# Projections of the second dense attention: 192 channels cut 128 + 64 instead of 96 + 96, products of 64 rows issued in pairs, images overlapped, normalisation on GpSimd

### What does this kernel compute?

```python
t = t + _L3_attn_ref(_ln_t(t), L3_attn_Wq, L3_attn_Wk, L3_attn_Wv, ...)

q = (x @ Wq).reshape(B, N, H, D).transpose(0, 2, 1, 3)      # 12 heads of 16
k = (x @ Wk).reshape(B, N, H, D).transpose(0, 2, 1, 3)
v = (x @ Wv).reshape(B, N, H, D).transpose(0, 2, 1, 3)
attn = jnp.einsum('bhnd,bhmd->bhnm', q, k) * SCALE           # SCALE = 0.25
r_p_k = tvk[iv] + thk[ih]      # row 0 of both tables belongs to the first token
```

### What does the change do?

The call of project_heads for L3 is replaced by a new function, project_tokens. Blank lines are left out of the diff.

```diff
+def project_tokens(nc, X, VH, scr, cst, w):
+    NR = 8
+    ORDER = [("qk", n) for n in range(6)] + [("V", 0), ("V", 2)]
+    NEXT = [("turn", n) for n in range(3)]
+    LAST = [("V", 1), ("V", 3)]
+    READER = {("turn", 0): "scalar", ("turn", 1): "vector", ("turn", 2): "scalar",
+              ("qk", 0): "scalar", ("qk", 1): "vector", ("qk", 2): "scalar", ("qk", 3): "vector", ("qk", 4): "scalar", ("qk", 5): "scalar",
+              ("V", 0): "vector", ("V", 2): "scalar", ("V", 1): "vector", ("V", 3): "scalar"}
+    with Stage(nc, "L3A") as st:
+        ring = st.ps("ring", [P, NR, 512])
+        tok = st.sb("tok", [P, 4, 2 * C])
...
+        low = [st.sb(f"channels_low{i}", [P, HW]) for i in range(2)]
+        high = [st.sb(f"channels_high{i}", [P, 512]) for i in range(2)]
+        wl, wh = st.sb("w_low", [P, 2, 3 * C]), st.sb("w_high", [P, 3 * C])
+        qk = [st.sb(f"qk{i}", [P, 3, HW]) for i in range(2)]
...
+        uses = [(0,) + u for u in NEXT]
+        for b in range(B):
+            uses += [(b,) + u for u in ORDER]
+            if b + 1 < B:
+                uses += [(b + 1,) + u for u in NEXT]
+            uses += [(b,) + u for u in LAST]
+        index = {u: n for n, u in enumerate(uses)}
+        count = [sum(READER[v[1:]] == READER[u[1:]] for v in uses[:n + 1]) for n, u in enumerate(uses)]
+        def used(eng, b, kind, n):
+            eng.wait_ge(emptied[READER[kind, n]], count[index[b, kind, n]])
...
+        @block.sync
+        def _(sp):
+            for dst, src in ((wl[:, 0, :], w["Wqkv"][0:P, :]), (wl[:, 1, :], w["Wqkv"][64:C, :]), (wh[0:64, :], w["Wqkv"][P:C, :]), (wh[64:P, :], w["Wqkv"][0:64, :]),
+                             (first[:, 0:1], w["tvk0"]), (first[:, 1:2], w["thk0"]), (firstv[:, 0, :], w["tvv0"]), (firstv[:, 1, :], w["thv0"])):
+                sp.dma_start(dst, src).then_inc(s_w, 16)
+            def rows(x, b, h, n):
+                return x[b * NH + h:b * NH + h + n, :, :].rearrange("h r n -> (h r) n")
+            for b in range(B):
+                x, s = qk[b % 2], s_out[b % 2]
+                used(sp, b, "qk", 0)
+                used(sp, b, "qk", 1)
+                sp.sem_inc(s_spw, 1)
+                sp.dma_start(rows(scr["q"], b, 0, 8), x[:, 0, :]).then_inc(s, 16)
+                used(sp, b, "qk", 2)
+                used(sp, b, "qk", 3)
+                sp.sem_inc(s_spw, 1)
+                sp.dma_start(rows(scr["q"], b, 8, 4), x[0:64, 1, :]).then_inc(s, 16)
+                sp.wait_ge(s_fk, 2 * b + 2)
+                used(sp, b, "qk", 5)
+                sp.sem_inc(s_spw, 1)
+                sp.dma_start(rows(scr["k"], b, 0, 4), x[64:P, 1, :]).then_inc(s, 16)
+                sp.dma_start(rows(scr["k"], b, 4, 8), x[:, 2, :]).then_inc(s, 16)
...
+        @block.gpsimd
+        def _(pool):
+            nc.gpsimd.memset(scale[0:64, :], 0.25)
+            nc.gpsimd.memset(scale[64:P, :], 1.0).then_inc(s_sc, 1)
+            for b in range(1, B):
+                pool.wait_ge(s_rs, b + 1)
+                pool.wait_ge(filled, index[b - 1, "turn", 2] + 1)
+                pool.sem_inc(s_pw, 1)
+                for t in range(T):
+                    i = nc.gpsimd.tensor_scalar(tok[:, t % 4, t // 4 * C:(t // 4 + 1) * C], X[:, b * T + t, :], mv[b % 2][:, t, 0:1], rstd[b % 2][:, t:t + 1],
+                                                ALU.subtract, ALU.mult)
+                i.then_inc(s_tok, 1)
+        @block.tensor
+        def _(pe):
+            def bank(b, kind, n):
+                at = index[b, kind, n]
+                if at >= NR:
+                    used(pe, *uses[at - NR])
+                return ring[:, at % NR, :]
+            def turn(b):
+                pe.wait_ge(s_tok, b + 1)
+                for f in range(2):
+                    o = bank(b, "turn", f)
+                    for q in range(4):
+                        mm = nc.tensor.transpose(o[:, q * P:(q + 1) * P], tok[:, q, 2 * P * f:2 * P * f + P], cst["ident"][:, :])
+                    mm.then_inc(filled, 1)
+                o = bank(b, "turn", 2)
+                for q in range(4):
+                    mm = nc.tensor.transpose(o[:, q * P:(q + 1) * P], tok[:, q, P:2 * P], cst["ident"][:, :])
+                mm.then_inc(filled, 1)
+            def heads(b, ms):
+                outs = {(m, f): bank(b, "qk", 2 * m + f) for m in ms for f in range(2)}
+                for m in ms:
+                    for f in range(2):
+                        nc.tensor.matmul(outs[m, f], wl[:, f, m * P:(m + 1) * P], low[b % 2][:, f * 512:(f + 1) * 512],
+                                         start=True, stop=False, skip_group_check=True)
+                return outs
+            def heads_high(b, ms, outs):
+                for m in ms:
+                    for f in range(2):
+                        rows = slice(64 * f, 64 * f + 64)
+                        nc.tensor.matmul(outs[m, f], wh[rows, m * P:(m + 1) * P], high[b % 2][rows, :],
+                                         start=False, stop=True, skip_group_check=True).then_inc(filled, 1)
+            def values(b, j):
+                outs = [bank(b, "V", 2 * f + j) for f in range(2)]
+                for f in range(2):
+                    for q in range(2):
+                        t = 4 * f + 2 * j + q
+                        nc.tensor.matmul(outs[f][:, q * C:(q + 1) * C], low[b % 2][:, t * P:(t + 1) * P], wl[:, f, 2 * C:3 * C],
+                                         start=(q == 0), stop=False, skip_group_check=True)
+                return outs
+            def values_high(b, j, outs):
+                for q in range(2):
+                    for f in range(2):
+                        rows, at = slice(64 * f, 64 * f + 64), (2 * j + q) * P
+                        mm = nc.tensor.matmul(outs[f][:, q * C:(q + 1) * C], high[b % 2][rows, at:at + P], wh[rows, 2 * C:3 * C],
+                                              start=False, stop=True, skip_group_check=True)
+                        if q == 1:
+                            mm.then_inc(filled, 1)
+            pe.wait_ge(s_w, NW)
+            turn(0)
+            for b in range(B):
+                for n in range(3):
+                    used(pe, b, "turn", n)
+                outs = heads(b, (0, 1))
+                heads_high(b, (0, 1), outs)
+                outs = heads(b, (2,))
+                vals = values(b, 0)
+                heads_high(b, (2,), outs)
+                values_high(b, 0, vals)
+                if b + 1 < B:
+                    turn(b + 1)
+                vals = values(b, 1)
+                values_high(b, 1, vals)
+        @block.scalar
+        def _(act):
+            def std(b):
+                if b < B:
+                    act.wait_ge(s_var, b + 1)
+                    nc.scalar.activation(rstd[b % 2][:, :], rstd[b % 2][:, :], ACT.Sqrt).then_inc(s_std, 1)
...
+            act.wait_ge(s_sc, 1)
+            std(0)
+            turned(0)
+            std(1)
+            for b in range(B):
+                std(b + 2)
+                head_rows(b, 0)
+                head_rows(b, 2)
+                head_rows(b, 4)
+                head_rows(b, 5)
+                values(b, 2)
+                if b + 1 < B:
+                    turned(b + 1)
+                values(b, 3)
...
+            def stats(b):
+                if b < B:
+                    for t in range(T):
+                        W.bn_stats(st6[:, t, :], X[:, b * T + t, :]).then_inc(s_bn, 1)
+                    dve.wait_ge(s_bn, T * (b + 1))
+                    pos(dve, s_tok, b - 1)
+                    for t in range(T):
+                        i = W.bn_aggr(mv[b % 2][:, t, :], st6[:, t, :])
+                    i.then_inc(s_mv, 1)
+                    dve.wait_ge(s_mv, b + 1)
+                    W.tensor_scalar(rstd[b % 2][:, :], mv[b % 2][:, :, 1], LN_EPS, None, ALU.add).then_inc(s_var, 1)
+            def inverse(b):
+                if b < B:
+                    dve.wait_ge(s_std, b + 1)
+                    W.reciprocal(rstd[b % 2][:, :], rstd[b % 2][:, :]).then_inc(s_rs, 1)
...
+            stats(0)
+            inverse(0)
+            dve.wait_ge(s_rs, 1)
+            for t in range(T):
+                i = W.tensor_scalar(tok[:, t % 4, t // 4 * C:(t // 4 + 1) * C], X[:, t, :], mv[0][:, t, 0:1], rstd[0][:, t:t + 1], ALU.subtract, ALU.mult)
+            i.then_inc(s_tok, 1)
+            stats(1)
+            turned(0)
+            inverse(1)
+            dve.wait_ge(s_w, NW)
+            dve.wait_ge(s_sc, 1)
+            for b in range(B):
+                stats(b + 2)
+                head_rows(b, 1)
+                inverse(b + 2)
+                head_rows(b, 3)
+                first_key(b, 1, 64)
+                first_key(b, 2, 0)
+                values(b, 0)
+                first_value(b)
+                if b + 1 < B:
+                    turned(b + 1)
+                values(b, 1)
@@ -3427,7 +3719,7 @@
         scr["sumsL3"] = dram("scr_sumsL3", [HEADS, P, HW])
```

(7 more changed lines are left out.)

73 lines of the change are left out of this document (added).

### Where does the old version spend its time?

How to read it: one execution, slowest core, us unless ns; L and a number is a source line. 1 busy time by engine, 2 the same in 40 slices (tenths; PEclk the granted TensorE clock), 3 DMA queues, 4 the chain that set the end, 5 groups by cost and what they waited for, 6 DMA issues and landing times. The chain is left out here.

```text
span 6202.7 us, 126873 instructions
## 1 busy us (share of the span) xinstructions
PE 5537.1 (89%) x43980; PEld 3071.1 (50%) x43980; DVE 3363.8 (54%) x4908; ACT 2454.3 (40%) x3318; POOL 2574.7 (42%) x2473
## 2 busy tenths in 40 slices
PE   8569999999997798899689699999999978789996
PEld 6463333333335333779458233333333328778885
DVE  4237777777774697545553466666666634621112
ACT  2225555555552221333422355555555541122221
POOL 0036556555651396331301555555555530161032
PEclk9689999999999898999799899999999999789998
DMA  4863344434433422000026433333333347476675
GB/s 144 258 202 94 90 92 94 93 91 92 95 80 81 136 88 58 25 2 2 5 61 198 120 108 107 104 108 108 104 108 106 104 151 236 166 240 225 205 235 176
DMA packets 840068, 742.62 MB, mean 120 GB/s; under 512 B 514917, under 2 KB 722597, under 8 KB 828966
## 3 DMA queue, kind: packets, MB, share of 16 engines
q1 hardware_dynamic: 827302, 711.16, 39.5%
q0 software_dynamic: 12288, 25.18, 1.2%
HBM read 464.33 MB, written 278.00 MB: 120 GB/s over the span
## 5 line engine op out<-in xcount | busy, mean ns | idle before, releaser
L1186 DVE TENSOR_REDUCE L3B_nmax<-L3B_R 128x1 bf16<-128x1024 f32 x768 | 941.1, 1227 | 635.1 <-PE L3B_R L1080 635.1
L1186 DVE TENSOR_REDUCE L0B_nmax<-L0B_R 128x1 bf16<-128x1024 f32 x768 | 937.0, 1222 | 392.5 <-PE L0B_R L1080 378.5
L1172 ACT ACTIVATE L0B_PT<-L0B_R 128x1024 f32<-128x1024 f32 x768 | 786.6, 1025 | 671.7 <-PE L0B_R L1090 642.8
L1172 ACT ACTIVATE L3B_PT<-L3B_R 128x1024 f32<-128x1024 f32 x768 | 753.3, 1024 | 575.9 <-PE L3B_R L1090 575.9
L1090 PE MATMUL L0B_R<-L0B_QS,L0B_KS 64*128 64x512 bf16 (+1 forms) x6144 | 804.6, 382 | 45.8 <-issue 39.1
L1116 PE MATMUL L3B_O<-L3B_PT,L3B_VA 128*64 128x512 f32 x3072 | 743.6, 605 | 0.0
L1090 PE MATMUL L3B_R<-L3B_QS,L3B_KS 64*128 64x512 bf16 (+1 forms) x6144 | 730.8, 377 | 2.9 <-DMA L3B_QS<-scr_max 2.9
L1090 PEld LDWEIGHTS L0B_R<-L0B_QS,L0B_KS 64*128 64x128 bf16 (+1 forms) x6144 | 260.8, 94 | 511.1 <-issue 207.1
L1090 PEld LDWEIGHTS L3B_R<-L3B_QS,L3B_KS 64*128 64x128 bf16 (+1 forms) x6144 | 299.3, 94 | 329.7 <-ACT L3B_PT L1172 5.7
L1111 PE MATMUL L0B_O<-L0B_PT,L0B_VA 128*32 128x256 f32 x6144 | 422.1, 392 | 1.2 <-issue 1.0
L3236 ACT ACTIVATE L3F_hidden<-L3F_H,L3F_weights 128x256 f32<-128x256 f32 x474 | 182.1, 484 | 488.7 <-PE L3F_H L3168 488.7
(11 more groups left out here) (397 smaller groups left out, 8499.9 us busy)
## 6 DMA issues: line engine op xcount, KB each, us to landing
L3F_weights<-in_L3F_w SPq DMA_DIRECT2D x79, 1251.0 KB, 5.9
scr_sumsL<-L3B_OT SPq DMA_DIRECT2D x96, 512.0 KB
L3C_sums<-scr_sumsL SPq DMA_DIRECT2D x96, 512.0 KB, 9.4
scr_rel<-L0R_terms SPq DMA_DIRECT2D x64, 384.0 KB
L0B_raw<-scr_rel SPq DMA_DIRECT2D x192, 128.0 KB
L3B_raw<-scr_rel SPq DMA_DIRECT2D x384, 64.0 KB
scr_parts<-L0B_qk_parts SPq DMA_DIRECT2D x96, 224.0 KB, 2.3
scr_parts<-L3B_qk_parts SPq DMA_DIRECT2D x96, 224.0 KB, 2.2
```

The lines of the kernel that those rows point to most:

```text
L1172: nc.scalar.activation(PT[:, (8 * u + j) % NPT, :, :], score_pair(u, j), ACT.Exp).then_inc(s_exp, 1)
L1186: nc.vector.tensor_reduce(nmax[:, u % 2, 4 * t:4 * t + 1], pair.rearrange("p j n -> p (j n)"), AX, ALU.max, negate=True).then_inc(s_mx, 1)
```

### What were the times without the change?

| | |
|---|---|
| median of 3 executions | 6197.68 us (6192.51 to 6201.0) |
| the profiled execution | 6204.73 us, span of its records 6202.7 us |
| TensorE busy | 5537.1 us (89%) |
| VectorE busy | 3363.8 us (54%) |
| ScalarE busy | 2454.3 us (40%) |
| GpSimd busy | 2574.7 us (42%) |
| granted TensorE clock, mean | 0.94 of full speed |
| HBM traffic | 464.33 MB read, 278.00 MB written |

### What did the forecast say?

TensorE's own stream bounds the stage. Seven periods shorter by 8.7 us give 61, the start 4.8, the last image 4: 69.8 us saved, median 6128 us, range 6119 to 6146 with the first rival, 6119 to 6140 by its own bounds.

### Did it help?

Change in run time: -1.2%.

The changed kernel takes 6130.1 us in the median of 4 executions (6126.1 to 6142.1), the kernel before 6199.3 in the same comparison. The ratio is 0.9884 with a 95% interval of 0.9865 to 0.9903, so some 60 to 84 us less; forecast were 6128 us, range 6119 to 6146. The median of the kernel before moved by 1.7 us with the executions added, and single executions of either kernel lie 10 to 30 us apart, so the stage itself is read from the traces, where it repeats within one us.

The account below looks back on a forecast made before the run.

Parts of the forecast that it names:

- TensorE's stream sets the stage: Per image, TensorE's own instructions set the time, 13.9 us against 22.6, other engines' work staying hidden.
- Pairs of 64 channels at one pass's time: 64-channel products run two side by side: 2.57 us an image for q and k, 1.30 for V.
- A visit at 0.32 us: TensorE's passage into the 64-row form for paired products and back costs 0.32 us; three an image, 0.96 us.
- The clock at the start: First products, behind the first transposes, assumed at 2.4 GHz at no cost; bound 0 to 1.8 us.
- Start: Statistics no longer wait for loads: first product at 3108.0 for 3112.8, 4.8 us saved.
- End: Landing of k sets the stage's end: stores issued from 3216.2, 5.3 us to the next stage, 4 us saved.
- What was to stay hidden: GpSimd's normalising with 4 us to spare, copies behind the transposes with one, evictions, statistics and stores all hidden behind TensorE.
- 4 us idle: Sign of the forecast: GpSimd's instructions at 1.0 us, with 4 us idle behind each eight.
- The first rival: A handoff opens a hole on TensorE in each image: 8 x 1.5 = 12 us, 6140; chance 0.12.
- One after another: Rival: pairs of 64-channel products do not overlap, 3.87 us more an image, 31 in all, 6159; chance 0.04.
- The clock: Rival: TensorE's clock falls between 0.50 and 1.00, period 18.5, 37 us more, 6165; chance 0.03.
- GpSimd as the bound: Rival: VectorE slows GpSimd's normalising, an image lasts 8d + 1.3 + 0.3; at d = 3, 6210; chance 0.02.

Follow-up runs that it names:

- experiment 9: Changed kernel with two 64-row visits an image, 34 idle transposes, earlier ScalarE root and VectorE copy: 6131.2 us; beside it the changed kernel rerun unaltered: 6144.1 us.
- experiment 2: Changed kernel with the normalised tokens of images 1 to 7 written by VectorE instead of GpSimd: median 6133.1 us, ratio 0.9888, stage 128.8 us.
- experiment 6: Kernel before, with only VectorE and ScalarE taking the first image's statistics and tokens without waiting for the loads: stage 191.6 us in a single execution.
- experiment 3: Changed kernel with the next image's transposes behind the last half of V instead of ahead: median 6145.4 us, ratio 0.9916, stage 136.4 us.
- experiment 8: Changed kernel with an image's last 64-channel V products beside the next image's first, two visits instead of three: stage 125.6 us, single execution.
- experiment 7: Changed kernel with 40 transposes of the identity while TensorE waits for the first tokens: stage 128.3 us, single execution.
- experiment 5: Changed kernel with VectorE waiting for all loads before its first statistics, as before: stage 134.8 us, single execution.
- experiment 4: Changed kernel with GpSimd writing each normalised tile twice, 16 instructions an image instead of 8: median 6170.9 us, ratio 0.994, stage 159.5 us.

### Why was the prediction right?

The median, 6130 against 6128, agrees to 2 us, and that is luck: in the traces the stage gave 65.6 us, not 69.8, and stages that the change does not touch move a single execution by more than that gap. The second set of executions of the same kernel (experiment 9) had a median of 6144.1, 14 us higher, though its stage was 0.6 us shorter. What held is the mechanism and, to 4 us, the size. One sum is off besides: the upper bounds, added up as the lower ones are, give 6144 and not 6140. Step by step:

- **TensorE's stream sets the stage: right.** No other engine's load mattered: VectorE with 2.3 us more an image left the stage as it was (experiment 2), and TensorE had no hole after the first image.
- **Pairs of 64 channels at one pass's time: right**, 3.85 us an image measured by their removal against 3.87. The distance from the experts' stage held at twice the width and with a signal on each product.
- **A visit at 0.32 us: mis-sized.** It is 0.40. I took what stands in the earlier trace rows between the first pass of 128 channels and the transposes. What it left out lies behind them: the second pass after the return starts 0.10 us late as well (in L902 x4 above, 1.82 us for four passes of 0.429). Over 21 visits that would be 1.7 us; the paired passes ran slightly closer than priced (a pair every 0.422 and 0.156 us for 0.429 and 0.162), and the period came out 0.19 over the sum, 1.4 us in seven. The Trainium skill (TensorEngine Tiling (Array Packing), Key Properties) has the drain at a change of mode; the trace agrees, and puts about 0.2 us on each of the two changes of a visit.
- **The clock at the start: wrong in size, and the bound held it only in part.** I took 0 and allowed 1.8 us. The products of the first image ran at 1.2 GHz until 15.8 us into the stage and cost 2.3 us, 1.8 in the second trace. My reason, that the products right behind the transposes had the full clock before, did not carry over. The clock rose at nearly the same distance from the stage's start as before (15.8 and 14.7 us, 15.2 before), and the first product now came at 11.1 instead of 16.1. So about half of what the earlier start gave was lost again; experiment 6 shows the same in the kernel before.
- **Start: right, but for that clock.** First product 5.0 us sooner, 4.8 forecast.
- **End: the right cause, 0.8 us short.** The store of k sets it; from its first issue to the next stage it took 5.9 us, not 5.3, and the last image up to that issue 11.1, not 10.9.
- **What was to stay hidden did.** GpSimd was done 4.4 us ahead of the next transposes (3213.03 to 3217.47), where I had four to spare; its idle time is 6.2 us an image, since the transposes themselves and the handoffs lie in it too, and the "4 us idle" of my list of signs left those out. The copies behind the transposes had 1.4 us to spare, where I had one. The first rival, holes by handoffs, did not come; putting the transposes last brought one of them back (0.83 us).
- **The rivals.** One after another: excluded, and its price, 31 us, came out as 28.8 when I made it so. The clock: 1.00 in every image behind the first. GpSimd as the bound: its instructions stayed at 0.99 us, and its model of 8d + 1.6 was too kind once it bound (17.4 for 18.3 us a period in the mean), because the clock falls in the holes it makes.

By parts, 22.6 us an image became 14.1. Pairing gave 3.9. The hole behind the transposes gave 1.0 (experiment 3). The other 3.6 are by the prices of the forecast, not by a run of their own: 6 banks for 8 save 8 passes of 0.429, 3.4, and four transposes 0.4; the hole ahead of the transposes and the passes that restarted behind both are some 1.0; the visits take 1.2 back. The largest of these, 3.4 us an image or some 27 of the 65.6, comes from cutting the results of q and k in blocks of 128 rows instead of 96. It was not tested by itself, and by its reasoning it does not need the new cut of the 192 channels: without pairs the stage was still 36.8 us shorter than before.

### What carries over to other kernels?

By the number of passes, a contraction of 192 is better cut 128 + 64 than 96 + 96 only if the 64 can stand beside another 64, and each separate group of such pairs costs 0.4 us here: gather them into few groups. Before an engine is relieved, ask whether it was late: the eight instructions moved to GpSimd freed VectorE of 2.3 us an image and the stage of nothing. At the start of a stage the statistics need not wait for the weights. And the order of one or two instructions there (a table load ahead of its first wait, the copy that TensorE waits for ahead of the next image's statistics), together with transposes that kept TensorE busy, took 4.1 us off the stage of experiment 8, more than a visit less in each of seven images; the three were not measured one by one, and the transposes without the rest gave nothing (experiment 7).

### What did the runs show of the hardware?

- TensorE's clock did not follow the first transpose. From there it took 3.6 us to rise before, 8.3 and 7.1 in the changed kernel, 9.1 when the start was later (experiment 5), and 8.8 when the kernel before started sooner with the same instructions (experiment 6). From the stage's start the rises lie close together: 15.2 us before, 15.8 and 14.7 in the changed kernel, 15.2 in experiment 6, with first transposes at 11.6, 7.5, 7.5 and 6.4. Experiment 5 is the exception: first transpose at 12.9, rise at 22.0. What decides this the runs do not show.
- Transposes alone do bring the full clock: with only transposes of the identity running on TensorE since the stage's start, the granted clock rose after 5.0 us (experiment 7) and 5.5 us (experiment 9); in the changed kernel, where TensorE stood idle for the first 7.5 us, it stayed at 0.50 until 15.8. The Trainium skill (TensorE: Matmul & The Clock Gate, Part 4) says otherwise; the measurement decides. In experiment 7 the clock fell again 0.8 us behind a hole of 2.0 us, in experiment 9 it held across one of 0.77.
- A passage through the 64-row form delays four passes by 0.09 to 0.10 us each: the first and the second on the way in and the first and the second on the way back (0.06 where that second one is a transpose).
- VectorE's work left GpSimd's tensor_scalar as it was, at 0.99 to 1.01 us a piece, even when GpSimd worked for 16 of 18 us (experiment 4).
